# A reordered feed-forward step with two layer buffers, and the outer residual added by an accumulating DMA

### What is the reference?

```python
x = _layernorm(x + gat(x, adj))                 # block 0
x0 = x                                          # the outer residual, x_outer in the kernel
for l in range(3):                              # blocks 1, 2, 3
    scores = leaky_relu(si[:, :, None] + sj[:, None, :] + attn_b[l])
    agg = softmax(where(mask, scores, -inf)) @ x
    h = layernorm(x + agg, g1[l], beta1[l])
    ff = gelu(h @ W1[l] + b1[l]) @ W2[l] + b2[l]
    x = layernorm(h + ff, g2[l], beta2[l])
x = _layernorm(x0 + x)                          # the outer residual and the outer norm
...                                             # blocks 4 and 5
```

### What was edited?

The layer's result goes into one of two buffers by turns (y2 and elu_r, which blocks 1 to 3 do not use otherwise). VectorE's scale and shift of the second norm move behind the scores and around split_h; the split of the sixth part of the activation moves ahead of the mixed sum. In block 3 GpSimd issues a DMA that reads x_outer from DRAM and adds it to the buffer. One step later VectorE takes the moments of the sum, GpSimd the root, VectorE a shift, and ScalarE applies the outer norm in place; the result is stored from the buffer.

```diff
+        shift2 = sb("shift2", [P, T])
-        x_saved = values
+        layer_out = (y2, elu_r)
...
+        def outer_unit(g, near):
+            return block_of(g, near) == FFN[-1]
...
@@ sync engine, step
-                if prev in (1, 2) and cur in FFN:
-                    save_layer(k - 1, prev)
...
-                if prev == FFN[-1] and cur == FFN[-1]:
-                    save_layer(k - 1, prev)
-                if cur == FFN[-1]:
...
-                    sp.dma_start(x_saved[:, :, :], x_outer[:, rows(k - cur * PAIRS), :]).then_inc(saved_in, 16)
+                if prev in (1, 2) and cur in FFN:
+                    save_layer(k - 1, prev, 1 - par)
+                if outer_unit(k - 2, cur):
+                    save_layer(k - 2, FFN[-1], par)
@@ gpsimd
+            def add_outer(g, par):
+                pool.wait_ge(x_ready, g - FFN0 + 1)
+                pool.sem_inc(taken, 1)
+                if k_is(g, FFN[-1] * PAIRS):
+                    pool.wait_ge(outer_saved, 16 * PAIRS)
+                    pool.sem_inc(taken, 1)
+                pool.dma_start(layer_out[par][:, :, :], x_outer[:, rows(g - FFN[-1] * PAIRS), :], accum_op=ALU.add)\
+                    .then_inc(outer_added, 16)
...
+                if outer_unit(k - 2, cur):
+                    n = k - 2 - FFN[-1] * PAIRS
+                    if known(k - 2, FFN[-1] * PAIRS + 1):
+                        pool.wait_ge(normed[2], n)
+                    rsqrt(2, n)
...
                 if prev == FFN[-1]:
-                    rsqrt(2, k - 1 - prev * PAIRS)
+                    add_outer(k - 1, 1 - par)
@@ scalar engine
+            def finish_outer(g, par):
+                act_e.wait_ge(outer_shift, g - FFN[-1] * PAIRS + 1)
+                for t in range(T):
+                    last = act_e.activation(layer_out[par][:, t, :], layer_out[par][:, t, :], ACT.Identity,
+                                            bias=shift2[:, t:t + 1], scale=rstd[2][:, t:t + 1])
+                last.then_inc(normed[2], 1)
...
                 if inner:
                     gelu(k, cur, 4)
                     gelu(k, cur, 5)
                     copy_xT(k + 2, front)
+                    if outer_unit(k - 2, cur):
+                        finish_outer(k - 2, par)
                     gelu(k, cur, 6)
                     gelu(k, cur, 7)
@@ vector engine
-            def scale_shift_x(f, l):
+            def scale_x(f, l, out):
...
+            def shift_x(f, l, out):
...
-                if l == FFN[-1] - 1:
...
-                    dve.tensor_tensor(y2[:, :, :], y2[:, :, :], x_saved[:, :, :], ALU.add).then_inc(outer_added, 1)
+            def moments_outer(g, par):
+                dve.wait_ge(outer_added, 16 * (g - FFN[-1] * PAIRS + 1))
+                layer_norm(2, g - FFN[-1] * PAIRS, layer_out[par])
...
                 def sum_layer():
...
-                    if prev == FFN[-1] and not k_is(k, FFN[-1] * PAIRS + 1):
-                        dve.wait_ge(normed[2], n)
-                    elif known(f1):
-                        dve.wait_ge(y2_saved, 16 * f1)
+                    if known(f1, 2):
+                        dve.wait_ge(y2_saved, 16 * (f1 - 1))
...
                 if inner and prev in FFN:
                     moments_of_layer()
...
+                if outer_unit(k - 2, cur):
+                    moments_outer(k - 2, par)
...
                     split_act(k, 4)
...
-                    if prev in FFN:
-                        scale_shift_x(f1, prev - 1)
+                    split_act(k, 5)
+                if outer_unit(k - 2, cur):
+                    shift_outer(k - 2)
                 if mid in FFN:
                     residual(k + 1, 1 - par, cur, mid)
                     moments_of_y(k + 1, 1 - par)
                     scale_shift_h(k + 1, mid - 1, y[:, 1 - par, :, :])
-                if prev == FFN[-1]:
-                    dve.wait_ge(outer_added, n + 1)
-                    layer_norm(2, n, y2)
-                if cur in FFN:
+                if cur in FFN and not inner:
                     split_act(k, 5)
...
                 if mid in FFN:
                     scores(k + 2, front, d_bank)
+                    if inner and prev in FFN:
+                        scale_x(f1, prev - 1, out)
                     split_h(k + 1, mid - 1)
+                    if inner and prev in FFN:
+                        shift_x(f1, prev - 1, out)
...
-                if prev == FFN[-1]:
-                    finish(2, n, y2, x_saved)
```

More of the change, by code:

```diff
@@ L155, in graph_stack @@
         outer_saved = sem("outer_saved")
-        saved_in = sem("saved_in")
         out_saved = sem("out_saved")
@@ L193, in graph_stack @@
         shift_made = sem("shift_made")
+        outer_shift = sem("outer_shift")
         d_made = sem("d_made")
@@ L363, in load_front, with save_layer @@
                 load_x(g, block_of(g, near), x_front, xs_in)
-            def save_layer(g, b):
+            def save_layer(g, b, par):
                 if b == FFN[-1]:
@@ L371, in save_layer @@
                 sp.sem_inc(taken, 1)
-                sp.dma_start(state[:, rows(g - b * PAIRS), :], (x_saved if b == FFN[-1] else y2)[:, :, :])\
-                    .then_inc(y2_saved, 16)
+                sp.dma_start(state[:, rows(g - b * PAIRS), :], layer_out[par][:, :, :]).then_inc(y2_saved, 16)
             def store(g, b, par):
@@ L407, in step @@
                     sp.sem_inc(taken, 1)
-                    if k_is(k, AVG_FIRST - 1):
-                        sp.wait_ge(y2_saved, 16 * LAYERS * PAIRS)
-                        sp.sem_inc(taken, 1)
                     sp.dma_start(values[:, :, :], state[:, rows(k + 1 - mid * PAIRS), :]).then_inc(av_in, 16)
@@ L446, in step @@
                     store(k, cur, par)
-                if prev in FFN and cur not in FFN:
-                    save_layer(k - 1, prev)
                 if mid in FFN and front is not None:
@@ L587, in copy_values @@
                     act_e.wait_ge(mixed, 2 * g)
-                if b == TOPK and isinstance(g, int):
-                    act_e.wait_ge(outer_added, PAIRS)
                 for c in range(2):
@@ L639, in step @@
                     act_e.wait_ge(rstd_ready[1], f1 + 1)
+                    out = layer_out[1 - par]
                     for t in range(T):
-                        last = act_e.activation(y2[:, t, :], y2[:, t, :], ACT.Identity, bias=shift[:, t:t + 1],
+                        last = act_e.activation(out[:, t, :], out[:, t, :], ACT.Identity, bias=shift[:, t:t + 1],
                                                 scale=rstd[1][:, t:t + 1])
                     last.then_inc(normed[1], 1)
+                if outer_unit(k - 2, cur) and not inner:
+                    finish_outer(k - 2, par)
                 if inner:
@@ L768, in shift_h, with shift_outer @@
                 last.then_inc(normed[0], 1)
-            def scale_shift_x(f, l):
+            def scale_x(f, l, out):
                 dve.wait_ge(normed[1], f + 1)
-                dve.tensor_tensor(y2[:, :, :], y2[:, :, :], wide(l, 2), ALU.mult).then_inc(x_scaled, 1)
+                dve.tensor_tensor(out[:, :, :], out[:, :, :], wide(l, 2), ALU.mult).then_inc(x_scaled, 1)
+            def shift_x(f, l, out):
                 dve.wait_ge(x_scaled, f + 1)
-                dve.tensor_tensor(y2[:, :, :], y2[:, :, :], wide(l, 3), ALU.add).then_inc(x_ready, 1)
-                if l == FFN[-1] - 1:
-                    n = f - (FFN[-1] - FFN[0]) * PAIRS
-                    dve.wait_ge(x_ready, f + 1)
-                    dve.wait_ge(saved_in, 16 * (n + 1))
-                    dve.tensor_tensor(y2[:, :, :], y2[:, :, :], x_saved[:, :, :], ALU.add).then_inc(outer_added, 1)
+                dve.tensor_tensor(out[:, :, :], out[:, :, :], wide(l, 3), ALU.add).then_inc(x_ready, 1)
+            def moments_outer(g, par):
+                dve.wait_ge(outer_added, 16 * (g - FFN[-1] * PAIRS + 1))
+                layer_norm(2, g - FFN[-1] * PAIRS, layer_out[par])
+            def shift_outer(g):
+                n = g - FFN[-1] * PAIRS
+                dve.wait_ge(rstd_ready[2], n + 1)
+                if known(g, FFN[-1] * PAIRS + 1):
+                    dve.wait_ge(normed[2], n)
+                dve.scalar_tensor_tensor(out=shift2[:, :], in0=mean_var[2][:, :, 0], scalar=-1.0, in1=rstd[2][:, :],
+                                         op0=ALU.mult, op1=ALU.mult).then_inc(outer_shift, 1)
             def take_scores(g, b, s_bank):
@@ L974, in step @@
                 f1 = k - 1 - FFN0
-                n = k - 1 - FFN[-1] * PAIRS
                 inner = cur in FFN and mid in FFN
@@ L983, in sum_layer @@
                     dve.wait_ge(normed[0], k)
-                    if prev == FFN[-1] and not k_is(k, FFN[-1] * PAIRS + 1):
-                        dve.wait_ge(normed[2], n)
-                    elif known(f1):
-                        dve.wait_ge(y2_saved, 16 * f1)
+                    if known(f1, 2):
+                        dve.wait_ge(y2_saved, 16 * (f1 - 1))
```

(11 more changed lines are left out.)

### What did one profiled run look like?

One profiled execution on the slowest core, in us unless ns is written; L12 is line 12 of the kernel. 1 busy time (PEld: TensorE's weight loads), 2 busy tenths in 40 slices (PEclk: granted clock), 3 DMA queues, 4 the chain that ended last, 5 costly groups with the idle time before them and its releaser, 6 DMA issues. The chain is left out here.

```text
span 2185.2 us, 40030 instructions
## 1 busy us (share of the span) xinstructions
PE 1950.9 (89%) x11697; PEld 1733.9 (79%) x11697; DVE 1844.3 (84%) x6399; ACT 1408.8 (64%) x2696; POOL 219.4 (10%) x184
## 2 busy tenths in 40 slices
PE   6999799999999899999999988998999777877774
PEld 5888698888888888888888777877888666766663
DVE  4777788888888988888888899999998767789997
ACT  3777566667766566766666665665665566666675
POOL 1111100000000000000000011111111010000000
PEclk8998799999999999999999999999999899989997
DMA  5566411110112211111111221121121255533332
GB/s 171 196 212 216 157 54 64 60 62 37 60 63 78 90 64 46 51 62 62 63 68 51 92 77 67 62 80 62 62 82 61 87 200 204 207 119 135 125 125 77
DMA packets 103033, 213.78 MB, mean 98 GB/s; under 512 B 7906, under 2 KB 65296, under 8 KB 102928
## 3 DMA queue, kind: packets, MB, share of 16 engines
q1 hardware_dynamic: 102928, 212.52, 26.6%
HBM read 52.06 MB, written 16.78 MB: 32 GB/s over the span
## 5 line engine op out<-in xcount | busy, mean ns | idle before, releaser
L545 ACT ACTIVATE act<-bank,vec 128x512 f32<-128x512 f32 x384 | 265.4, 691 | 385.6 <-PE bank L1125 290.6
L1138 PE MATMUL bank<-w_hi,act_hi 128*128 128x256 f32 x1536 | 452.5, 295 | 14.4 <-DVE act_lo L966 14.4
L1141 PE MATMUL bank<-w_hi,act_lo 128*128 128x256 f32 x1536 | 433.4, 282 | 0.0
L1140 PE MATMUL bank<-w_lo,act_hi 128*128 128x256 f32 x1536 | 432.6, 282 | 0.0
L502 POOL TENSOR_TENSOR rstd<-var_eps,neg_half 128x4 f32<-128x4 f32 x160 | 199.8, 1249 | 1865.8 <-DVE var_eps L739 1865.8
L1123 PE MATMUL bank<-h_hi,w_hi 128*128 128x512 f32 x768 | 320.1, 417 | 49.4 <-DVE y L943 39.1
L966 DVE TENSOR_TENSOR act_lo<-act,act_hi 128x512 fp32r<-128x512 f32 x384 | 256.3, 689 | 63.6 <-ACT act_hi L546 63.1
L1138 PEld LDWEIGHTS bank<-w_hi,act_hi 128*128 128x128 f32 x1536 | 290.0, 189 | 23.7 <-DVE act_lo L966 18.0
L1124 PE MATMUL bank<-h_lo,w_hi 128*128 128x512 f32 x768 | 308.0, 401 | 0.0
L1125 PE MATMUL bank<-h_hi,w_lo 128*128 128x512 f32 x768 | 307.9, 401 | 0.0
L1140 PEld LDWEIGHTS bank<-w_lo,act_hi 128*128 128x128 f32 x1536 | 290.1, 189 | 5.6
(11 more groups left out here) (92 smaller groups left out, 3354.3 us busy)
## 6 DMA issues: line engine op xcount, KB each, us to landing
x_front<-state SPq DMA_DIRECT2D x80, 512.0 KB, 3.3
x_mix<-state SPq DMA_DIRECT2D x80, 512.0 KB, 2.9
state<-y SPq DMA_DIRECT2D x64, 512.0 KB, 2.9
act<-in_adj_dram SPq DMA_DIRECT2D x32, 512.0 KB, 4.9
x_front<-in_x_dram SPq DMA_DIRECT2D x16, 512.0 KB, 4.9
x_mix<-in_x_dram SPq DMA_DIRECT2D x16, 512.0 KB, 5.6
x_outer<-y SPq DMA_DIRECT2D x16, 512.0 KB, 4.3
adj_mask<-edges SPq DMA_DIRECT2D x64, 128.0 KB, 2.3
```

What stands on the lines that cost most here:

```text
L545: act_e.activation(act[:, ft % 2, :], HID[ft % 4][:, :], ACT.Gelu, bias=vec[:, c:c + 1])
L1138: pe.matmul(o, act_hi[:, ft % 4, col], w2_hi[:, ft, :], start=(ft == 0 and t % 2 == 0), stop=False, skip_group_check=True)
L1140: pe.matmul(o, act_hi[:, ft % 4, col], w2_lo[:, ft, :], start=False, stop=False, skip_group_check=True)
L1141: last = pe.matmul(o, act_lo[:, ft % 4, col], w2_hi[:, ft, :], start=False, stop=(ft == FT - 1), skip_group_check=True)
```

### How fast was the old version?

| what | value |
|---|---|
| median of 3 runs | 2184.95 us (2183.33 to 2189.57) |
| the profiled execution, its span | 2188.1 us, 2185.2 us |
| TensorE, VectorE, ScalarE, GpSimd busy in the span | 1950.9, 1844.3, 1408.8, 219.4 us |
| VectorE busy in the ten stretches of 31 us that were read in the second layer | 27.07 us of 31 on average |
| VectorE busy in block 3, 1475 to 1500 us | 23.23 us of 25 |
| TensorE and ScalarE busy in block 3, 1475 to 1500 us | 22.96 and 12.27 us of 25 |
| x_outer from y, 512 KB, from issue to landing | 4.3 us |
| in one unit of block 3, VectorE from the end of split_h (1467.2) to the end of the layer's moments (1475.9) | 8.7 us |

### What did the forecast say?

The prediction took VectorE's work, which TensorE waits for, to bound the third layer; about 40 us there and some 3 us from the other two layers gave 2185 - 43 = 2142 us, 8 times in 10 between 2122 and 2174.

### Faster or slower?

New time over old: 0.9731, so faster.

The changed kernel takes 2127.82 us (median of 4 runs, 2125.9 to 2130.57) beside 2187.14 us for the kernel before on the same chip: a ratio of 0.9731, 95% interval 0.971 to 0.9752, or 59.3 us less. The profiled execution spans 2129.0 us, 56.2 less than before.

The account below looks back on a forecast made before the run.

Parts of the forecast that it names:

- the sum of 43 us: Whole kernel: predicted gain, about 40 us from the third layer and some 3 us from the other two.
- The third layer: Feed-forward layer three: a unit falls from 32.6 us to 29.8 to 30.3, 2.5 us times 16, about 40 us.
- VectorE's load: Third layer: VectorE's work limits the unit; about 2.7 us of it go, leaving 27.8 us a unit.
- The load of 30.5 us: Third layer: VectorE's assumed work a unit before the change, from which 2.7 us were taken.
- The first two layers: Feed-forward layers one and two: the mixed sum 1.8 us earlier wins only TensorE's remaining wait, some 3 us in all.
- its own bound: First two layers: the earlier mixed sum can win at most TensorE's remaining wait, some 0.5 us a unit.
- The way to slower: Third layer: accumulating DMA takes 13 us against 8.7, VectorE stands 4.3 us a unit, about 2210 us; slower 0.10.

### Why was the prediction right, and where its sum was not?

The direction and the range held. Of the sum of 43 us, one term was far too small, one was close, and one was missing, and the two errors partly cancelled.

The main cause of the gain, 59.3 us, is VectorE's program, which TensorE waited for. In all three layers it was put in another order, so that the mixed sum (VectorE's sum of the next unit's mixed values and its input, which TensorE's next products wait for) comes earlier; in the third it was also made shorter. With the order alone undone the kernel took 2177.2 us against 2127.8, 49.3 us more, and by its trace some 27 of them come before the third layer starts. With the addition of the outer residual alone put back on VectorE, in 14 of the third layer's 16 units, it took 2146.7 us, 18.8 more; with the outer normalization back as well, 2165.0, 37.2 more in all. In the third layer the two gains overlap and don't simply add: of the 3.29 us that a unit wins there, the order undone costs 1.51 and the work put back 2.69. The two buffers are no cause by themselves: before, none of VectorE's sums of the layer waited for a buffer; they make room for the new order.

The third layer: the prediction said that a unit would fall from 32.6 us to between 29.8 and 30.3, since VectorE would still have to carry 27.8 us of work; 40 us in all. It fell to 29.34, with 27.2 us of work, and the lead grew by 44.6 us. The reason given, VectorE's load, held: each piece that was put back came through whole. Two sizes were off. The load of 30.5 us that it started from is shown by no row, and measured 29.8; it took the outer work for 5.3 us a unit, by multiplying the mean time of one instruction by four, but such records overlap. The kernel before had 44 normalizations with a mean of 406 ns that were busy for 15.1 us, 0.34 us each, and VectorE's work in a unit of the third layer was only 4.5 us above the second layer's (29.81 and 25.34). And the time VectorE was idle or waiting also fell, from 2.8 us of each unit to 2.1, which the sum did not count.

The first two layers: the prediction said that the earlier mixed sum could win there only the wait that TensorE had left, some 0.5 us a unit, and put 3 us into the sum. This is the term that was mis-sized. The lead at the third layer's start was 24.7 us, and a unit went from 29.10 to 28.22 us at the very same VectorE work of 25.3 us. With the order undone the unit was back at 29.1. Even by its own bound, 0.5 us in some 30 units is 15 us, not 3; and the bound was too low, because the idle time counted only half of the loss. Of 0.89 us a unit, 0.49 was idle time and 0.40 stood in the records as busy. In ten units the matmuls that open each hidden product took 411 ns on average before and 400 after, which is 1.8 of the 4.0 us. About 2.1 are the tail of the last matmul ahead of a wait: in a run without waits the next matmul starts 0.12 us after it, but its record lasts 0.28 us, and that much of a wait counts as busy. By the starts of the records, the steps from a second product to the next hidden product took 9.3 us in ten units before and 2.4 after, 6.9 less, where only 4.9 had been idle time.

The passage to the next block was missing from the sum, and 13.1 us of the gain were given back there. The outer norm now runs one step later than before: the step behind the third layer's first sum, without any of it, won 5.9 of the 44.6 us, but the last two units fall into the first steps of block 4. There ScalarE's program has the outer normalization ahead of the exponentials that VectorE needs next; it waits for a shift that VectorE makes only at its step's end, and VectorE then stood 6.2 and 6.1 us for the exponentials. A store was also issued late behind two loads, and the next sum waited 3.8 us for it. With the normalization put behind the exponentials and that store ahead of the loads, the kernel took 2119.7 us, so about 8 of the 13 us had this cause. What the other 5 are stays open; the clock granted to TensorE was also lower there than before, 0.55 on average over 35 us against 0.71.

That the time fell into the predicted range of 2122 to 2174 us is in part luck. The first two layers brought some 22 us more than was said and the third some 5, and the passage took 13 back; the kernel that has 8 of these 13 us again, at 2119.7, lies below the range.

The way to slower did not come about, but with nothing to spare. The prediction gave the accumulating DMA 8.7 us, the time VectorE spent before from splitting h to the end of the layer's moments. That time shrank too, since the moved shift now fills part of it: in one unit the shift ended at 1418.95 us and the statistics of the sum began at 1425.59, 6.6 us later. The issue began 0.7 us after the shift, and the DMA took 5.9 us from issue to landing, which is those 6.6 us. VectorE waited for it only 0.5 us in 360 us, but a transfer of 13 us, as the prediction feared, would by these numbers have stood in its way for some 6.4 us a unit and not 4.3. In two of the third layer's units the chain of work that ended last runs through the transfer itself, 5.9 and 5.8 us long.

### What carries over to other kernels?

A piece of work can go to a DMA and an engine with time to spare at a gain of its full length if the engine it leaves has no slack: with an addition of 1.23 us put back on VectorE, a unit of the third layer took 1.24 us longer. Order the work of such an engine by what the other engine waits for: with the same instructions, that alone won 0.89 us a unit in the first two layers, where the profile showed 0.49 us of idle time. Take the time of a run of equal instructions from their busy sum and not from the mean of one, as their records can overlap: 0.34 us each by the sum here, 0.41 by the mean. And when work is put off by a step, look at the steps behind the end of its loop, where it meets another program order.

### What did the runs show of the hardware?

The same 512 KB of x_outer took 3.7 us from issue to landing as a plain load of the sync engine (the kernel before, its third layer), 5.0 with the addition back on VectorE, where the DMA traffic of the third layer peaked at 280 GB/s (147 in the kernel before, in slices of some 8 us), and 5.9 as an accumulating DMA issued by GpSimd. Whether the issue by GpSimd or the addition makes the last one longer is not shown: no kernel here has a plain load of GpSimd. The table of DMA issues of the changed kernel, with KB and median us to landing:

```profile
y<-x_outer POOLq DMA_DIRECT2D x8, 512.0 KB, 5.9
elu_r<-x_outer POOLq DMA_DIRECT2D x8, 512.0 KB, 5.9
```

The record of it on GpSimd is only 0.92 us long, as its source view shows (min, median and max in ns):

```profile
L500 POOL DMA_DIRECT2D y<-x_outer x8: 914/920/1069, 1242.7 to 1640.1; - x8
```

The Trainium skill, Perfetto Trace Analysis, section "DMA Instruction — SWDGE (GPSIMD)", says that the profiled end of such an instruction is when the descriptors are written and not when the data has moved; the trace agrees, 0.92 us against 5.9. The Trainium skill, DMA: Bandwidth & Descriptors, section "Anatomy of one DMA — SWDGE (gpsimd) path", gives 2.0 us and the bytes at 436 GB/s for a DMA of GpSimd, by which 512 KB would be an estimated 3.2 us; the accumulating one measured 5.9, so for it the measurement decides.
